# A decoder block's attention masks: sixteen small blocks in the second stage, half-width masks in the first

## What was changed

The second stage's masks by query become sixteen matmuls of 32 by 32 that fill all four banks ahead of both score groups, from a new copy `TURNS` of the mask. In the first stage one more row of queries and keys (`edge`) masks the corner where queries 0 to 63 would meet keys 64 to 127, and the mask matmuls cover only the two diagonal blocks, 256 columns for 512, after the scores instead of before them. In all three stages the two score groups by query stand together, ahead of `values(tail, 1)`, which stood between them.

```diff
+        TURNS = sb("turns", [P, 4, P], BF16)
+        edge = sb("edge", [P, 2, P], F16)
...
-        SA = Stage("a", 0, rows=6 * HD, depth=6 * HD, tanh=True, acc=X)
+        SA = Stage("a", 0, rows=6 * HD, depth=6 * HD + 1, tanh=True, acc=X)
...
             swap("b", 2)
+            for r in range(4):
+                for c in range(4):
+                    sp.dma_start(TURNS[32 * r:32 * r + 32, c], MASK["b"][32 * c:32 * c + 32]).then_inc(s_turns, 16)
...
-            def masks(s, u, turned):
+            def masks(s, u, turned, start=True):
 
                 for r in range(2):
                     own = slice(HALF * r, HALF * r + HALF)
                     other = slice(HALF - HALF * r, P - HALF * r)
                     for i, src, to in ((0, MASKS, own), (1, SWAPS, other)):
-                        pe.matmul(BK[2 * u + i][to], identb[own, own],
-                                  bc(src[s.name][own, turned], 1, [HALF, HG, P]), start=True, stop=False)
+                        out = BK[2 * u + i][to].rearrange("p (h n) -> p h n", n=P)
+                        at = to if s.name == "a" else slice(0, P)
+                        last = pe.matmul(out[:, :, at], identb[own, own],
+                                         bc(src[s.name][own, turned, at], 1, [HALF, HG, at.stop - at.start]),
+                                         start=start, stop=not start)
+                return last
+
+            def masks_by_query():
+
+                for turn_ in range(4):
+                    for r in range(4):
+                        c = (r + turn_) % 4
+                        own = slice(32 * r, 32 * r + 32)
+                        pe.matmul(BK[r][32 * c:32 * c + 32], identb[own, own], bc(TURNS[own, c], 1, [32, HG, P]),
+                                  start=True, stop=False, tile_position=(32 * r, 32 * c))
 
             def scores_by_query(tile, u):
 
-                c, own_mask = tile.k, tile.s.name == "c"
+                c, opens, closes = tile.k, tile.s.name != "b", tile.s.name != "a"
                 at, rows = slice(c * P, (c + 1) * P), tile.s.depth
-                if not own_mask:
-                    masks(tile.s, u, 0)
                 for hh in range(HG):
                     for i in range(2):
                         own = slice(HALF * i, HALF * i + rows)
                         last = pe.matmul(BK[2 * u + i][:, hh * P:(hh + 1) * P], QA[tile.buf][own, HG * u + hh, at],
-                                         KA[tile.buf][own, HG * u + hh, at], start=own_mask and hh == 0,
-                                         stop=(hh == HG - 1))
-                last.then_inc(tile.s.t["s_m"], 1)
+                                         KA[tile.buf][own, HG * u + hh, at], start=opens and hh == 0,
+                                         stop=closes and hh == HG - 1)
+                return last
 
             def scores_by_key(tile, u):
...
-                if not own_mask:
+                if not opens:
                     masks(tile.s, u, 1)
...
+                if not closes:
+                    last = masks(tile.s, u, 1, start=False)
                 last.then_inc(tile.s.t["s_t"], 1)
...
             def attend(front, mid, tail, fill):
...
                 if front:
                     if front.k == 0:
                         pe.wait_ge(loaded[front.buf], 64 * front.loads)
+                        if front.s.name == "a" and front.chunk < 2:
+                            pe.wait_ge(edged[front.buf], 64)
                         if front.s.name != "a" and front.chunk < 2:
                             pe.wait_ge(padded[front.buf], 64 if front.s.name == "b" else 128)
                     wait(pe, t["e"], 2 * front.n - 3)
                     if mid and not tail:
-                        pe.wait_ge(t["mx"], 2 * mid.n + 1)
-                    scores_by_query(front, 0)
+                        pe.wait_ge(t["mx"], 2 * mid.n + 2)
+                    if front.s.name == "b":
+                        wait(pe, t["e"], 2 * front.n - 2)
+                        masks_by_query()
+                    last = scores_by_query(front, 0)
+                    if front.s.name != "a":
+                        last.then_inc(t["s_m"], 1)
+                    wait(pe, t["e"], 2 * front.n - 2)
+                    last = scores_by_query(front, 1)
+                    if front.s.name != "a":
+                        last.then_inc(t["s_m"], 1)
+                    if front.s.name == "a":
+                        for u in range(2):
+                            masks(front.s, u, 0, start=False).then_inc(t["s_m"], 1)
                 if tail:
                     values(tail, 1)
-                if front:
-                    wait(pe, t["e"], 2 * front.n - 2)
-                    if mid and not tail:
-                        pe.wait_ge(t["mx"], 2 * mid.n + 2)
-                    scores_by_query(front, 1)
                 fill(0)
...
             stage_loop(SA, None, SB, attend, work)
             pe.wait_ge(s_swap, 64)
+            pe.wait_ge(s_turns, 256)
             stage_loop(SB, SA, None, attend, work)
...
+            act.wait_ge(s_edge, 2)
+            for b in range(2):
+                for part, dst in ((1, QA[b]), (0, KA[b])):
+                    for i in range(2):
+                        row = HALF * i + SA.rows
+                        nc.scalar.dma_start(dst[row:row + 1].rearrange("r s (t n) -> r (s t) n", n=P),
+                                            bc(edge[HALF - 1:HALF, part], 1, [1, SL * C, P])).then_inc(edged[b], 16)
...
+            nc.vector.tensor_scalar(edge[:, 0], maskf[:, 0, :], STEP / NEG, None, ALU.mult).then_inc(s_edge, 1)
+            dve.wait_ge(s_edge, 1)
+            nc.vector.tensor_scalar(edge[:, 1], edge[:, 0], STEP, None, ALU.add).then_inc(s_edge, 1)
```

More of the change, by code:

```diff
@@ L338, in build @@
         s_steps, s_narrow, s_wide = sem("s_steps"), sem("s_narrow"), sem("s_wide")
+        s_turns = sem("s_turns")
+        s_edge, edged = sem("s_edge"), [sem(f"edged{i}") for i in range(2)]
         padded = [sem(f"padded{i}") for i in range(2)]
@@ L702, in scores_by_key @@
                         pe.matmul(BK[2 * u + i][:, hh * P:(hh + 1) * P], KA[tile.buf][own, HG * u + hh, at],
-                                  QA[tile.buf][own, HG * u + hh, at], start=own_mask and hh == 0, stop=False)
+                                  QA[tile.buf][own, HG * u + hh, at], start=opens and hh == 0, stop=False)
                 for hh in range(HG):
@@ L707, in scores_by_key @@
                         last = pe.matmul(BK[2 * u + i][:, hh * P:(hh + 1) * P], SEL[own, HG * u + hh, :],
-                                         SH[tile.par][own, :], start=False, stop=(hh == HG - 1))
+                                         SH[tile.par][own, :], start=False, stop=closes and hh == HG - 1)
+                if not closes:
+                    last = masks(tile.s, u, 1, start=False)
                 last.then_inc(tile.s.t["s_t"], 1)
```

## The program it belongs to

```python
# first stage
scores = jnp.einsum('bhid,bhjd->bhij', Q, K) / scale
QJ = jnp.einsum('bhid,hde->bhie', jnp.tanh(Q), J_attn)
scores = scores + lambda_attn * jnp.einsum('bhie,bhje->bhij', QJ, jnp.tanh(K))
scores = jnp.where(jnp.triu(jnp.ones((S, S), dtype=bool), k=1), -jnp.inf, scores)
out = jnp.einsum('bhij,bhjd->bhid', jax.nn.softmax(scores, axis=-1), V)
# second stage
scores = jnp.einsum('bhld,bhsd->bhls', qh, kh) * scale
scores = jnp.where(attn_mask == 0, jnp.asarray(NEG, scores.dtype), scores)
out = jnp.einsum('bhls,bhsd->bhld', jax.nn.softmax(scores, axis=-1), vh)
# third stage: causal attention over 4 groups of 32 rows, then routed experts
x = x + _L0_ffn_ref(_layernorm(x, axis=-1), ...)
```

## Baseline

| | us |
|---|---|
| median of 3 runs (lowest to highest) | 1032.05 (1031.47 to 1037.23) |
| the profiled execution's own time | 1036.96 |
| its span in the profile | 1034.8 |
| TensorE (PE) matmul busy | 812.7 (79%) |
| VectorE (DVE) busy | 586.5 (57%) |
| ScalarE (ACT) busy | 475.6 (46%) |
| GpSimd (POOL) busy | 422.1 (41%) |
| mask matmuls, four forms together | 54.3 + 54.8 + 52.1 + 52.1 |

### Profiler output for the unedited kernel

The page is one execution under the profiler, slowest core; times in us unless marked ns, Lnnn a source line. Parts: engine busy times, 40 slices in busy tenths (PEclk is TensorE's granted clock), DMA queues, the critical chain, the costliest instruction groups (busy, mean ns, idle before and its releaser), DMA issues. The chain is left out here.

```text
span 1034.8 us, 29126 instructions
## 1 busy us (share of the span) xinstructions
PE 812.7 (79%) x11652; PEld 528.6 (51%) x11652; DVE 586.5 (57%) x1547; ACT 475.6 (46%) x813; POOL 422.1 (41%) x620
## 2 busy tenths in 40 slices
PE   3499999999999999998678999888358428877630
PEld 2255565555656666654445666655236315656530
DVE  3445455566666666553247777674678418766510
ACT  2256455554555555443135555554147228666300
POOL 5333222333333333210664444210087740777775
PEclk9689899999999999999889999998579859989875
DMA  6765457553643333322642222211011332443332
GB/s 185 162 138 112 85 117 146 123 124 79 158 113 109 108 108 109 96 74 68 142 118 71 76 63 63 64 32 43 20 42 46 131 118 69 99 77 41 31 34 26
DMA packets 71982, 93.66 MB, mean 91 GB/s; under 512 B 11760, under 2 KB 62896, under 8 KB 68016
## 3 DMA queue, kind: packets, MB, share of 16 engines
q1 hardware_dynamic: 58576, 80.93, 31.3%
q0 software_dynamic: 12128, 8.86, 6.2%
q10 hardware_dynamic: 1152, 2.10, 0.7%
HBM read 47.19 MB, written 45.12 MB: 89 GB/s over the span
## 5 line engine op out<-in xcount | busy, mean ns | idle before, releaser
L1006 ACT ACTIVATE PR<-BP 128x1024 f32<-128x1024 f32 x192 | 197.7, 1030 | 128.4 <-PE BP L707 128.4
L1287 DVE TENSOR_REDUCE negmax<-BP 128x8 f16<-128x1024 f32 x192 | 230.8, 1220 | 44.1 <-PE BP L688 42.5
L716 PE MATMUL BO<-PR,Vc 128*32 128x128 f32 x3072 | 126.6, 284 | 1.3 <-ACT PR L1006 0.9
L716 PEld LDWEIGHTS BO<-PR,Vc 128*32 128x32 f32 x3072 | 73.8, 111 | 33.2 <-issue 18.3
L1608 POOL DMA_INDIRECT out<-KA,orow x40 | 65.7, 1644 | 56.9 <-issue 51.6
L1320 DVE TENSOR_TENSOR X<-BW,X 128x128 f32<-128x128 f32 x64 | 18.7, 292 | 123.5 <-PE BW L770 123.5
L702 PE MATMUL BP<-QA,KA 64*128 64x128 f16 (+1 forms) x1536 | 78.2, 223 | 10.8 <-DVE negmax L1287 8.5
L1497 POOL TENSOR_SCALAR ve<-mv 128x4 f32<-128x4 f32 x24 | 5.5, 229 | 189.3 <-DVE mv L1186 189.3
L1571 POOL COPY Vc<-arena 128x108 f32<-128x108 f32 x96 | 26.7, 278 | 129.4 <-PE BO L716 83.4
L707 PE MATMUL BP<-SH,SEL 64*128 64x128 f16 x1536 | 76.7, 220 | 2.7 <-issue 2.7
L688 PE MATMUL BP<-KA,QA 64*128 64x128 f16 (+1 forms) x1536 | 77.5, 222 | 1.1 <-DMA KA<-kstack_c 1.1
(11 more groups left out here) (319 smaller groups left out, 1992.1 us busy)
## 6 DMA issues: line engine op xcount, KB each, us to landing
QA<-qstack_a SPq DMA_DIRECT2D x16, 384.0 KB
KA<-kstack_a SPq DMA_DIRECT2D x16, 384.0 KB
XE<-hid SPq DMA_DIRECT2D x8, 650.0 KB, 6.7
arena<-XE SPq DMA_DIRECT2D x7, 650.0 KB, 4.3
KA<-in_w SPq DMA_DIRECT2D x14, 256.0 KB, 4.2
QA<-qstack_b SPq DMA_DIRECT2D x16, 192.0 KB
KA<-kstack_b SPq DMA_DIRECT2D x16, 192.0 KB
QA<-qstack_c SPq DMA_DIRECT2D x16, 192.0 KB
```

What stands on the lines that cost most here:

```text
L716: last = pe.matmul(pvT[32 * hh:32 * hh + 32, (g // GS) * P:(g // GS + 1) * P], Vc[tile.par][:, h, :], PR[:, h, :], start=(g % GS == 0), st ...
L1006: nc.scalar.activation(PR[:, SL * u:SL * u + SL, :].rearrange("p h n -> p (h n)"), BP[u][:], ACT.Exp).then_inc(t["e"], 1)
L1287: nc.vector.tensor_reduce(negmax[:, :, SL * u:SL * u + HG], BP[u][:].rearrange("p (i h n) -> p i h n", i=2, h=HG), AX.X, ALU.max, negate=T ...
```

## Forecast, written ahead of the run

TensorE was taken as the limit in the second stage, busy 211.07 of 215 us. First stage -11, second +19, third +5 and setup nearly nothing gave +13 us: 1044 us, range 1018 to 1062.

## On the chip

The edit cost 1.8% of the run time.

The changed kernel takes 1053.18 us (median of 4 runs, 1042.81 to 1055.39) against 1031.76 us before (1028.02 to 1037.23). The ratio is 1.0184 with a 95% interval of 1.0102 to 1.0265: slower, by 1.0 to 2.7%. The profiled execution took 1055.39 us and spans 1053.5 us in the profile (1034.8 before).

The account below looks back on a forecast made before the run.

Parts of the forecast that it names:

- The wait for the exponential in the second stage: Second stage: masks now wait for the exponential's end, while TensorE began earlier before; about 0.45 us a tile added.
- The uncovered copy of the sums: Copy after the values, no longer covered by masks and scores: adds about 0.35 us a first-stage tile, 0.4 in the second.
- The sixteen blocks: Second stage: sixteen small mask blocks by query should take about 0.55 us for 0.68.
- Second stage in all: Second stage, waits added less work saved: 32 x (0.45 + 0.4 - 0.26) = +19 us.
- the saving of the first stage: First stage: cheaper masks and scores save about 0.7 us a tile; with 0.35 lost to the copy, -11 us.
- The mask groups: First stage: two merged half-width mask groups should cost about 0.33 us for 0.68.
- 16 merged score matmuls: First stage: merged scores by query should take 0.53 us for 0.66.
- Third stage: Third stage: the same two waits cost about 0.15 us a tile, +5 us in all.
- The setup copies: Copies during setup: should add nearly nothing to the time.

## Looking back

### Why the prediction was right in its direction and low in its sum

The main cause of the loss is two waits of TensorE for ScalarE that the kernel before did not have, and both were shown alone. One is for the exponential (1.04 us): sixteen blocks over all four banks cannot start until it has read the second pair of banks, while the old masks began with the first pair. The other is for the copy of the value sums (0.37 us), which the second score group by query, with its masks, used to cover. Putting the two score groups together ahead of the values, with all masks as they were, took the kernel from 1030.35 to 1054.54 us. Adding only the wait for the exponential that sixteen blocks over four banks need, with nothing else changed, took it from 1032.58 to 1053.14 us. Taken away one after the other from the changed kernel, they give the time back: 1053.18 us as changed, 1042.51 with the old order, 1030.62 with the blocks also cut in two groups so that the first needs no exponential. The two waits add up: on a chunk of four second-stage tiles (25.99 us before) the order alone costs 1.75 us and the wait alone 2.10, together 3.85; the cheaper work gives back 0.42 us a tile (the blocks take 0.37 us for 0.68, the merged scores 0.55 for 0.66), 1.68 a chunk; and the remaining 2.17 is what the whole change shows, 28.17 us or +2.18. TensorE's waits from 270 to 465 us agree: 12.4 and 10.3 us in the whole change, 12.8 and 9.9 where each is alone.

The prediction was 1044 us, slower, in a range of 1018 to 1062. Its two waits were the right ones; one saving was not there, and the close figure for the second stage is in part luck. Clean chunks below are chunks of four tiles in which TensorE has no long standstill. Step by step:

- The wait for the exponential in the second stage, put at 0.45 us a tile: 2.10 / 4 = 0.53 when added alone. Right in kind, a little low.
- The uncovered copy of the sums, put at 0.4 us a tile in the second stage: 1.75 / 4 = 0.44 when the order alone is changed. Putting the old order back into the changed kernel gains only (28.17 - 27.47) / 4 = 0.18, since there the copy stays partly uncovered (4.3 us of waits for 10.3) and the merged scores' 0.11 is given up. In the first stage 0.35 was put, and 1.39 / 4 = 0.35 was measured with the order alone.
- The sixteen blocks, put at 0.55 us with no row behind it: 0.37 us in the trace. Blocks on sixteen different corners of the array ran at the same time: sixteen matmuls of 0.385 us median each are done in 0.37 us between neighbours. The Trainium skill, "TensorEngine Tiling (Array Packing)", Key Properties, says that different tiles can work in parallel; the trace agrees with it.
- Second stage in all, put at +19 us: eight chunks of +2.18 us are +17.4 us. The two costs were put at 0.85 us a tile and are 0.96, the saving at 0.26 and is 0.42, so the errors cancelled; that was luck.
- The step that failed is the saving of the first stage, put at 0.7 us a tile and -11 us after the copy. A clean chunk went from 27.45 to 27.06 us: 0.1 us a tile, -3 us for the stage. The mask groups did shrink about as put, to 0.34 us for both by query. But 16 merged score matmuls were put at 0.53 us for 0.66 and took 0.69 to 0.84, on average 0.77: their second half waits up to 0.29 us for the same exponential. That is 0.24 us a tile, or 7.5 of the 8 us by which the stage was missed. The prediction counted that wait in the second and third stages and not in the first. The wait needs both moves: from 45 to 262 us TensorE's weight loads for the groups by query wait 3.9 us for the exponential in the whole change, but 0.2 us with the order alone changed, where masks still run ahead of the scores, and 0.4 us with half-width masks in the old order, where the values run between the two groups. In the old order the half-width masks save 1.59 / 4 = 0.40 us a tile, but little of it reached the whole time (1028.21 us for 1030.35 with that half of the change alone): the granted clock from 64 to 262 us was 0.89 in its profile for 0.96 before, and why stays open.
- Third stage, put at +5 us: clean chunks grew from 24.72 to 25.05 us, +2.6 us for eight, as they do with the order alone. The profiled execution lost 7.4 us more at the stage's end, where this line shows TensorE at a granted clock of 0.51 for 17.5 us; in the kernel before, a stretch of 3.5 us near there stands at 0.51 (the line's first numbers: start, end, length, PE busy):

```profile
721.00:738.50 17.50, 16.72 (x184) 11.41 (x184) 6.29 (x24) 6.31 (x10) 0.44 (x2) 0.51 0.01 2
```

With the same order and the old masks the stage ended without that. The clock's fall there is not explained by the order, and it stays open.

By the starts of the maxima the 18.7 us between the two profiled executions are: first stage -6.9 (about 3 in clean chunks, the rest in chunks that met fewer or shorter gaps), second +17.0, the stretch between second and third -2.0, third until its last two chunks +2.8, its end +7.4, and 0.3 at both ends of the kernel together.

The setup copies were put at nearly nothing. The first maxima start at 45.07 us for 44.85, but the sixteen copies for the new mask do show later:

```profile
35.16 10.40 SPq L471 DMA_DIRECT2D turns<-masks_b  x16
...
70.95 0.62 PE L706 MATMUL BP<-KA,QA 49*128 49x128 f16 x16 [2.19 <-DMA KA<-kstack_a]
```

SyncE issues them for 10.4 us ahead of the first stage's next transfers. The keys of the second chunk are then asked for at 59.89 us for 55.34, and TensorE waits 2.2 us for them. The other two profiles with these copies show the same wait, of 4.5 and 2.1 us, and the four without them don't, so the copies are its likely cause; removing them alone was not tried.

### What to carry to other kernels

Before work is merged or moved on an engine that is always busy, look at what the moved piece was covering: here a mask group of 0.34 us stood where a 1.04 us exponential or a 0.37 us copy still ran on another engine, so what its removal saved came back as waiting. A cheaper form that needs all of a double buffer at once gives up the double buffering, and that is paid in every pass. Cut so that each half needs only its own buffer, it no longer waits; here its saving went with the wait, as eight blocks took 0.34 us like the four matmuls they replace. Read a repeating stage by its clean chunks, which here repeat to 0.01 us, while whole runs of one kernel spread by about 2%; and read the granted clock beside them, since here a gain of 1.6 us a chunk was mostly lost again to a lower clock.

### What the runs showed of the hardware that was not expected

- Sixteen mask matmuls of 32 by 32 with 512 columns, in four row groups, four column groups and four banks, took 0.37 us to the next group's start; eight of them over two banks take 0.34 us, and so does one group of four 64 by 64 ones, with half as much mask as the sixteen.
- In the array the shape change has a price of its own, about 0.1 us: eight score matmuls take 0.23 us when matmuls of the same shape follow them (362.67 to 362.90 us in the kernel before) and 0.33 us when another shape does (360.38 to 360.71); a half-width mask group takes 0.13 us ahead of another one (136.91 to 137.04 in the changed kernel) and 0.21 to 0.24 us ahead of another shape (137.04 to 137.25, 132.92 to 133.16). The Trainium skill, "TensorEngine Tiling (Array Packing)", Key Properties, says that a change of the tiling mode drains TensorE; the trace agrees in kind, with this 0.1 us.
- After a gap of 3.5 us the granted clock was 0.50, the lower of its two levels (1.2 GHz), for 9.9 us; a gap of 2.4 us in the kernel before was followed by 6.9 us at 0.51. The pass with the longer gap took 12.23 us for 6.57, so a gap costs more than its own length.
